# An adaLN block with latent attention on eight cores: all tokens loaded, normalised and turned ahead of the modulation sections, and the last chunk of each section summed on TensorE

## The chip, the cores and the metric

The kernel runs on all 8 cores of one Trainium2 chip. Core 4b + t computes the 128 tokens of tile t of sequence b, and no core waits for another. The metric is the device time of the slowest core, in microseconds. Five engines work in each core, each through its own queue in program order: TensorE (PE), VectorE (DVE), ScalarE (ACT), GpSimd (POOL), and SyncE (SP), which here issues every DMA. Engines wait for each other through semaphores.

## The reference

```python
mod = (_silu(L0_c) @ L0_wmod).reshape(2, 6, 1, -1)
sa, ca, ga, sb, cb, gb = (mod[:, 0], ..., mod[:, 5])
ga = (2 * (ga >= 0) - 1) * jnp.maximum(jnp.abs(ga), 0.25)   # gb alike
h = _layernorm(x, axis=-1) * (1 + ca) + sa
x = x + ga * attn(h)        # latent attention, 32 heads
h = _layernorm(x, axis=-1) * (1 + cb) + sb
x = x + gb * ffn(h)         # one linear layer with 8 averaged LoRA pairs
```

x is 2 x 512 x 512 in fp32, L0_wmod is 512 x 3072: six sections of 512 x 512 (`SHIFT_A`, `SCALE_A`, `GATE_A`, `SHIFT_B`, `SCALE_B`, `GATE_B`). In the attention, h times w_qa gives a query latent of 192 and h times w_kva a key latent of 64 and a rotary part of 64. Both latents are normalised by their root mean square. Queries are needed for the core's own 128 tokens, keys for all 512 of its sequence.

## The kernel before

**Tiling.** A core holds its sequence as four tiles of 128 tokens, its own first (`x_own`), the three others behind (`x_rest`). The width 512 is four chunks of 128. Layer norm runs with tokens on partitions; PE then transposes ("turns") the normalised tile, so that channels lie on partitions, in `turn_bank[c]` for chunk c. There the scale and the shift of a channel are per-partition scalars, `mod_col`, and one instruction per chunk makes `h_t`.

**The modulation columns.** A section's column is the sum over four chunks k of its rows times `s_col[:, k]`, the silu of c, summed also over partitions. DVE makes the sum over k (`sum_chunk`: L667 for k = 0, L668 for the others) in `mod_sum`; PE sums over partitions with matmuls whose result is one column wide (`mod_columns`, L343). For the left half of `SCALE_A` ACT multiplies each chunk (L968), POOL adds two of them (L1157) and PE adds the rest by accumulation (L430). DVE sums the right half, in pieces of 128 columns, and all of `SHIFT_A` in pieces of 256.

**The stretch ahead of the scores.** SP loads c, the own tokens and the identity, then eight pieces of 256 KB for `SCALE_A` and `SHIFT_A` (L300), the three other token tiles (L302), the latent weights in two parts, group 0 of the heads, tables, and `GATE_A`. PE keeps its clock up with 16 matmuls on ones (`keep_warm`, L395), turns the own tile (L419), makes the columns, computes the own tile's query latent (L442) and keys (L399), turns the three other tiles, multiplies group 0's weights (`absorb(0)`, L357 and L358), turns the query latent (L451), then computes the keys of tiles 1 to 3, the queries of group 0 and the first scores (L479). DVE computes the statistics of tiles 1 to 3 (L675, L678) behind the modulation sums, and normalises tiles 2 and 3 (L714); ACT takes the square root (L947) and normalises tile 1 (L952). ACT and DVE make h_t of the own tile's 128 tokens first (L957), and of the other 384 after they are turned (L957, L773).

**The slots.** Behind it run 32 slots, one per head, each with one head's scores, the maximum and exponential of it, and older heads' transposes, values and output products. The order is written out by hand. `SUMMED_IN` names for each later section the slot at whose end DVE adds each of the four chunks; −2 and −1 are two places ahead of slot 0. `absorbed_low` (L722, L724) is DVE's half of splitting an absorbed weight, on which PE's next absorb waits.

## Time and profile before

| what | value |
|---|---|
| three executions | 176.3, 177.51 (median), 178.69 us |
| the profiled execution: span of its slowest core, 7 | 173.2 us |
| its spans over the eight cores | 170.4 to 173.2 us |
| PE busy on core 7 | 158.2 us, 91% of the span |
| DVE, ACT, POOL busy | 75%, 60%, 52% |
| chain that ended last | PE 64%, DVE 19%, DMA 5% |
| DMA | 27.48 MB, 159 GB/s on average |

The span runs from the first to the last instruction of a core. The times of the executions hold what lies around it as well; of the profiled execution itself the page gives the span alone, and the median of the three executions stands 4.3 us above it. Busy shares are averages over the whole; in this kernel the first 36 us, ahead of the scores, are another stage than the slots, with other waits.

### The profile page before, as it was taken

The page shows a single profiled execution, that of the slowest core. Times are in us where ns is not written, and L with a number is a line of the kernel's source. Part 1 is how long each engine was busy: PE and PEld are TensorE (multiplying, and loading weights), DVE is VectorE, ACT ScalarE, POOL GpSimd, SP SyncE. Part 2 cuts the span into 40 slices and gives each one's busy share as a digit, 9 for nine tenths or more (in the row PEclk, how much of TensorE's full clock was granted, in tenths as well). Part 3 has the DMA queues.
Part 4 walks back from the last instruction along what each step waited for, and adds up shares of the span by engine and source line. Part 5 has one row for each costly group of instructions (what it writes and reads, how often), then busy time and mean ns, then how long its engine had stood idle before and what let it go on. Part 6 is the DMA issues. An engine that isn't in the chain of part 4 may idle for free.

```text
span 173.2 us, 2700 instructions; the slowest of 8 cores (170.4 to 173.2 us)
## 1 busy us (share of the span) xinstructions
PE 158.2 (91%) x879; PEld 129.4 (75%) x879; DVE 130.5 (75%) x267; ACT 103.5 (60%) x236; POOL 90.2 (52%) x93
## 2 busy tenths in 40 slices
PE   7936999999899997899979989999999999999594
PEld 7935999766678676677868768687788877789494
DVE  2195636996978589976898599889789899579812
ACT  6240645576676689546764765886976878770300
POOL 1010032644584738554865756757748787659800
PEclk9995579999999999789999999999999999999879
DMA  5899889999653910083254300792679805200001
GB/s 78 141 376 303 265 290 272 336 257 358 219 195 62 325 58 0 0 182 121 45 202 142 163 2 0 150 316 83 250 134 349 303 0 212 91 0 4 0 2 61
DMA packets 11726, 27.48 MB, mean 159 GB/s; under 512 B 1728, under 2 KB 3392, under 8 KB 10560
## 3 DMA queue, kind: packets, MB, share of 16 engines
q1 hardware_dynamic: 11712, 27.30, 51.1%
q8 instruction: 7, 0.11, 0.3%
q14 instruction: 7, 0.06, 0.1%
HBM read 27.04 MB, written 0.26 MB: 158 GB/s over the span
## 4 chain that ended last, share of the span: by engine, by line
PE 64%; DVE 19%; DMA 5%; ACT 4%; issue 3%; SPq 3%
PE ps L509 8%; DMA wm_a<-in_w_mod 5%; PE ps L495 5%; PE ps L357 5%; PE ps L479 4%; PE ps L358 4%; PE ps L538 4%; PE ps L482 3%; PE ps L485 3%; DVE q_sin L736 3%; PE ps L540 3%; PE ps L523 3%; PE ps L539 3%; PE ps L399 2%; PE ps L638 2%
## 5 line engine op out<-in xcount | busy, mean ns | idle before, releaser
L1196 POOL TENSOR_TENSOR wo_lo<-wo_in,wo_hi 128x512 fp32r<-128x512 f32 x29 | 38.8, 1339 | 17.4 <-ACT wo_hi L1057 17.4
L1204 POOL TENSOR_TENSOR probs<-probs,row_rec 128x512 f32<-128x512 f32 x25 | 26.0, 1040 | 26.5 <-DVE row_rec L837 26.0
L869 DVE TENSOR_REDUCE neg_max<-ps 128x1 f32<-128x512 f32 x32 | 21.8, 682 | 10.2 <-PE ps L485 10.2
L1095 ACT ACTIVATE probs<-ps,neg_max 128x512 f32<-128x512 f32 x32 | 22.0, 689 | 12.0 <-DVE neg_max L869 11.8
L1077 ACT ACTIVATE pt_hi<-ps 128x512 fp32r<-128x512 f32 x32 | 19.2, 600 | 10.1 <-PE ps L495 9.7
L846 DVE TENSOR_TENSOR pt_lo<-ps,pt_hi 128x512 fp32r<-128x512 f32 x32 | 21.9, 686 | 2.7 <-ACT pt_hi L1077 2.4
L1057 ACT ACTIVATE wo_hi<-wo_in 128x512 fp32r<-128x512 f32 x32 | 19.9, 629 | 0.1
L495 PEld LDWEIGHTS ps<-ident,probs 128*128 128x128 f32 x128 | 15.9, 141 | 5.0 <-DVE probs L840 0.7
L495 PE MATMUL ps<-ident,probs 128*128 128x128 f32 x128 | 19.2, 272 | 0.2 <-DVE pt_lo L846 0.2
L479 PE MATMUL ps<-kt_hi,q_hi 128*128 128x512 f32 x32 | 14.4, 451 | 0.0
L538 PE MATMUL ps<-wo_hi,v_lo 128*128 128x512 f32 x28 | 12.3, 438 | 2.3 <-issue 2.2
L395 PE MATMUL ps<-ones 128*128 128x128 f32 x66 | 13.1, 372 | 1.0 <-POOL eps_ln L1153 1.0
L1163 POOL TENSOR_TENSOR wl<-rope_in,wh 128x256 fp32r<-128x256 f32 x8 | 5.8, 729 | 15.1 <-ACT wh L983 15.1
L357 PE MATMUL ps<-wq_in 128*128 128x64 f32 x64 | 13.2, 288 | 0.6 <-DVE wh L724 0.6
L668 DVE SCALAR_TENSOR_TENSOR mod_sum<-wm,s_col,mod_sum 128x512 f32<-128x512 f32 x12 | 12.8, 1062 | 0.4
L482 PE MATMUL ps<-kt_hi,q_lo 128*128 128x512 f32 x32 | 12.9, 402 | 0.0
L485 PE MATMUL ps<-kt_lo,q_hi 128*128 128x512 f32 x32 | 12.8, 400 | 0.0
L395 PEld LDWEIGHTS ps<-ones 128*128 128x128 f32 x66 | 12.0, 278 | 1.0 <-POOL eps_ln L1153 1.0
L357 PEld LDWEIGHTS ps<-wq_in 128*128 128x128 f32 x64 | 9.8, 188 | 2.7 <-DVE wh L724 0.8
L540 PE MATMUL ps<-wo_hi,v_hi 128*128 128x512 f32 x28 | 11.3, 402 | 0.0
L539 PE MATMUL ps<-wo_lo,v_hi 128*128 128x512 f32 x28 | 11.0, 393 | 0.0
L358 PE MATMUL ps<-wq_in 128*64 128x64 f32 x64 | 10.5, 246 | 0.0
(164 smaller groups left out, 349.7 us busy)
## 6 DMA issues: line engine op xcount, KB each, us to landing
wo_in<-in_wo_pack SPq DMA_DIRECT2D x8, 1024.0 KB, 7.6
wq_in<-in_wq_pack SPq DMA_DIRECT2D x8, 512.0 KB, 6.8
wm<-in_w_mod SPq DMA_DIRECT2D x16, 256.0 KB, 6.8
wm_a<-in_w_mod SPq DMA_DIRECT2D x8, 256.0 KB, 7.3
rope_in<-in_rope_pack SPq DMA_DIRECT2D x8, 256.0 KB, 7.2
wv_in<-in_wv_pack SPq DMA_DIRECT2D x8, 256.0 KB, 4.0
w_ffn_sb<-in_w_ffn SPq DMA_DIRECT2D x1, 1024.0 KB, 10.8
x_rest<-in_x SPq DMA_DIRECT2D x3, 256.0 KB, 9.5
```

The costliest lines, as they stand in the source:

```text
L357: mm(bank[:, h * P:h * P + KVR], wq_in[:, g % RAW_WQ, h, 0:P], w_k, start=True, stop=True)
L395: mm(bank[:, 0:P], ones[:, :], ones[:, :], start=True, stop=True)
L479: mm(bank[:, :], q_hi[:, g % 2, cols], kt_hi[:, :], start=True, stop=False)
L495: last = turn(t_bank[i % 2][:, j * P:(j + 1) * P], probs[:, i % PROBS, j * P:(j + 1) * P], ident[:, :])
L538: mm(o_bank[:, :], lo[:, cols], wo_hi[:, r, :], start=(m == 0), stop=False)
L846: v.tensor_tensor(pt_lo[:, g % 2, :, h, :], t_bank[i % 2][:, :].rearrange("p (j q) -> p j q", q=P), pt_hi[:, g % 2, :, h, :].bitcast(fp32) ...
L869: v.reduce_max(neg_max[:, i % PROBS:i % PROBS + 1], s_bank[i % 2][:, :], AX_X, negate=True).then_inc(max_ready, 1)
L1057: a.activation(wo_hi[:, m % WO_RING, :], wo_in[:, m // GH % 2, m % GH, :], ACT.Copy).then_inc(wo_hi_ready, 1)
L1077: a.activation(pt_hi[:, g % 2, :, h, :], t_bank[i % 2][:, :].rearrange("p (j q) -> p j q", q=P), ACT.Copy).then_inc(t_hi_ready, 1)
L1095: a.activation(probs[:, i % PROBS, :], s_bank[i % 2][:, :], ACT.Exp, bias=neg_max[:, i % PROBS:i % PROBS + 1], accum_out=row_sum[:, i % PR ...
L1196: gp.tensor_tensor(wo_lo[:, m % WO_RING, :], wo_in[:, m // GH % 2, m % GH, :], wo_hi[:, m % WO_RING, :].bitcast(fp32), ALU.subtract).then_ ...
L1204: gp.tensor_tensor(probs[:, n % PROBS, :], probs[:, n % PROBS, :], row_rec[:, n % PROBS:n % PROBS + 1].broadcast_to((P, S)), ALU.mult).the ...
```

## The change

Tokens: SP loads the three other tiles right behind the identity, ahead of the eight pieces of modulation rows. DVE, ACT and PE do the statistics, normalisation and turning of all tiles ahead of any modulation work. The latent weights come in one load; group 1's weights are loaded ahead of `GATE_A`.

Columns: for both sections DVE sums chunks 0 to 2, 512 wide, and PE takes the last chunk as it was loaded, with `s_col[:, 3]` as the moving column, then adds the sum of the three (`early_columns`). Each section has its own bank. ACT and POOL take no part.

h_t: one instruction for all 512 tokens of a chunk, chunks 0 and 1 on DVE, 2 and 3 on ACT; the query latent takes the chunks in the order 0, 2, 1, 3, and the keys of tiles 0 and 1 follow ahead of `absorb(0)`. Around it ACT and DVE handle the first keys ahead of group 0's absorbed weights. `GATE_A`'s four chunks are summed in slots 1, 2, 3 and 4. The names of semaphores and the counts waited for follow. The diff, cut to its core:

```diff
@@ -25,6 +25,7 @@
 
 WARM_UP = 16
 KEEP_WARM = 3
+CHUNKS = 0, 2, 1, 3
 KEEP_WARM_EARLY = 4
...
@@ -47,7 +48,7 @@
 
 SUM_AT = {GATE_A: 0, SHIFT_B: 1, GATE_B: 2, SCALE_B: 0}
 
-SUMMED_IN = {GATE_A: (-2, -1, 0, 0), SHIFT_B: (10, 11, 11, 12), GATE_B: (15, 15, 18, 18), SCALE_B: (23, 26, 30, 31)}
+SUMMED_IN = {GATE_A: (1, 2, 3, 4), SHIFT_B: (10, 11, 11, 12), GATE_B: (15, 15, 18, 18), SCALE_B: (23, 26, 30, 31)}
...
@@ -295,21 +295,20 @@
             sp.dma_start(c_in[:, :], c_col).then_inc(ld_c, 16)
             sp.dma_start(x_own[:, :], x[0:P, :]).then_inc(ld_x[0], 16)
             sp.dma_start(ident[:, :], ident_in).then_inc(ld_ident, 16)
+            for t in range(1, KT):
+                sp.dma_start(x_rest[:, t - 1, :], x[t * P:(t + 1) * P, :]).then_inc(ld_x[t], 16)
             for place, section in enumerate((SCALE_A, SHIFT_A)):
                 for k in range(HC):
                     sp.dma_start(wm_a[:, place, k, :], w_mod[section, :, k, :]).then_inc(ld_mod[section][k], 16)
-            for t in range(1, KT):
-                sp.dma_start(x_rest[:, t - 1, :], x[t * P:(t + 1) * P, :]).then_inc(ld_x[t], 16)
-            sp.dma_start(w_l[:, :, 0:QR], w_lat[:, :, 0:QR]).then_inc(ld_lat_q, 16)
-            sp.dma_start(w_l[:, :, QR:LAT], w_lat[:, :, QR:LAT]).then_inc(ld_lat_k, 16)
+            sp.dma_start(w_l[:, :, :], w_lat).then_inc(ld_lat, 16)
             load_wq(0)
             sp.dma_start(gq[:, :], g_lat_q).then_inc(ld_gain, 16)
             sp.dma_start(gk[:, :], g_lat_k.partition_broadcast(P)).then_inc(ld_gain, 16)
             sp.dma_start(ropek[:, :, :, :], rope_k).then_inc(ld_rope, 16)
             sp.dma_start(ropeq[:, :, :], rope_q).then_inc(ld_rope, 16)
+            load_wq(1)
             load_mod(GATE_A, 0)
-            for g in range(1, RAW_WQ):
-                load_wq(g)
+            load_wq(2)
...
@@ -419,41 +418,41 @@
                     last = turn(turn_bank[c][:, t * P:(t + 1) * P], xn[:, t, c * P:(c + 1) * P], ident[:, :])
                 last.then_inc(turned, 1)
 
...
+            def early_columns(place, section):
+
+                bank = mod_bank[place]
+                chunk = [slice(n * P, (n + 1) * P) for n in range(HC)]
+                pe.wait_ge(ld_mod[section][HC - 1], 16)
+                for n in range(HC):
+                    mm(bank[:, n:n + 1], wm_a[:, place, HC - 1, chunk[n]], s_col[:, HC - 1:HC], start=(n == 0), stop=False)
+                pe.wait_ge(early_summed, place + 1)
+                for n in range(HC):
+                    last = mm(bank[:, n:n + 1], mod_sum[:, place, chunk[n]], ones[:, 0:1], start=False, stop=(n == HC - 1))
+                last.then_inc(mod_done, 1)
+
             turn_tokens(0)
             keep_warm(KEEP_WARM_EARLY)
-
-            pe.wait_ge(scale_act, HC)
-            pe.wait_ge(scale_added, 1)
-            for n in range(HC // 2):
-                cols = slice(n * P, (n + 1) * P)
-                for k, part in enumerate((mod_sum[:, 0, cols], wm_a[:, 0, 2, cols], wm_a[:, 0, 3, cols])):
-                    mm(mod_bank[:, n:n + 1], part, ones[:, 0:1], start=(k == 0), stop=(k == HC - 2))
-            pe.wait_ge(scale_summed, 2)
-            for n in range(HC // 2, HC):
-                mm(mod_bank[:, n:n + 1], mod_sum[:, 0, n * P:(n + 1) * P], ones[:, 0:1], start=True, stop=True)
-            keep_warm(KEEP_WARM)
-            pe.wait_ge(mod_summed, 2)
-            mod_columns(mod_bank, HC, 1).then_inc(mod_done, 1)
-
-            keep_warm(KEEP_WARM)
-            pe.wait_ge(ld_lat_q, 16)
-            for c in range(HC):
-                pe.wait_ge(own_modulated, c + 1)
-                last = mm(q_lat_bank[:, 0:QR], h_t[:, c, 0:P], w_l[:, c, 0:QR], start=(c == 0), stop=(c == HC - 1))
-            last.then_inc(q_lat_done, 1)
-            pe.wait_ge(ld_lat_k, 16)
-            key_latents(0)
             for t in range(1, KT):
                 turn_tokens(t)
+            pe.wait_ge(silu_ready, 1)
+            early_columns(0, SCALE_A)
+            keep_warm(KEEP_WARM_EARLY)
+            early_columns(1, SHIFT_A)
+            keep_warm(KEEP_WARM)
+            pe.wait_ge(ld_lat, 16)
+            for n, c in enumerate(CHUNKS):
+                pe.wait_ge(h_dve if c < 2 else h_act, c % 2 + 1)
+                last = mm(q_lat_bank[:, 0:QR], h_t[:, c, 0:P], w_l[:, c, 0:QR], start=(n == 0), stop=(n == HC - 1))
+            last.then_inc(q_lat_done, 1)
+            key_latents(0)
+            key_latents(1)
             absorb(0)
             pe.wait_ge(q_tok_ready, 1)
             for j in range(2):
                 last = turn(q_bank[:, j * P:(j + 1) * P], q_tok[:, j * P:(j + 1) * P], ident[:, :])
             last.then_inc(q_lat_turned, 1)
-            pe.wait_ge(rest_act, 2)
-            pe.wait_ge(rest_dve, 2)
-            for t in range(1, KT):
-                key_latents(t)
+            key_latents(2)
+            key_latents(3)
             query(0, 0)
             query(0, 1)
...
@@ -689,23 +688,6 @@
 
             norm_tokens(0)
             norm_scales(0)
-            dve.wait_ge(silu_ready, 1)
-
-            for section, place, first_col, done in ((SCALE_A, 0, H // 2, scale_summed), (SHIFT_A, 1, 0, mod_summed)):
-                width = (H - first_col) // 2
-                for k in range(HC):
-                    dve.wait_ge(ld_mod[section][k], 16)
-                    for n in range(2):
-                        cols = slice(first_col + n * width, first_col + (n + 1) * width)
-                        if k > 0:
-                            dve.wait_ge(dve_step, chain[0] - 1)
-                        last = sum_chunk(place, wm_a[:, place, k, cols], k, cols)
-                        if k < HC - 1:
-                            last.then_inc(dve_step, 1)
-                            chain[0] += 1
-                        else:
-                            last.then_inc(done, 1)
-                            dve.wait_ge(dve_step, chain[0])
             norm_tokens(1)
 
             norm_scales(1)
@@ -713,6 +695,14 @@
             for t in range(2, KT):
                 v.tensor_scalar(xn[:, t, :], tokens(t), mv[:, t, 0:1], rs[:, t:t + 1],
                                 ALU.subtract, ALU.mult).then_inc(xn_dve, 1)
+            dve.wait_ge(silu_ready, 1)
+            for place, section in enumerate((SCALE_A, SHIFT_A)):
+                for k in range(HC - 1):
+                    dve.wait_ge(ld_mod[section][k], 16)
+                    last = sum_chunk(place, wm_a[:, place, k, :], k)
+                    if k < HC - 2:
+                        link(last)
+                last.then_inc(early_summed, 1)
...
@@ -760,27 +750,19 @@
                         sum_chunk(SUM_AT[section], wm[:, k, :], k).then_inc(chunk_summed if k < HC - 1 else mod_summed, 1)
 
 
+            dve.wait_ge(turned, KT)
+            dve.wait_ge(mod_ready, 2)
+            for c in range(2):
+                v.tensor_scalar(h_t[:, c, :], turn_bank[c][:, :], mod_col[:, 0, c:c + 1],
+                                mod_col[:, 1, c:c + 1], ALU.mult, ALU.add).then_inc(h_dve, 1)
+
             dve.wait_ge(q_nrm, 1)
             link(v.tensor_scalar(nrm[:, 0:1], nrm[:, 0:1], QR ** -0.5 / SCALING, EPS_RMS / SCALING, ALU.mult, ALU.add))
             link(v.reciprocal(rms[:, 0:1], nrm[:, 0:1]))
             v.tensor_scalar(q_tok[:, 0:QR], q_lat_bank[:, 0:QR], rms[:, 0:1], None, ALU.mult)
             v.tensor_scalar(q_tok[:, QR:2 * P], q_lat_bank[:, P:QR], rms[:, 0:1], None,
                             ALU.mult).then_inc(q_tok_ready, 1)
-            dve.wait_ge(turned, KT)
-
-            dve.wait_ge(mod_ready, 2)
-            for c in range(2):
-                v.tensor_scalar(h_t[:, c, P:S], turn_bank[c][:, P:S], mod_col[:, 0, c:c + 1],
-                                mod_col[:, 1, c:c + 1], ALU.mult, ALU.add).then_inc(rest_dve, 1)
-
-            dve.wait_ge(mod_done, 1)
-            sum_sections(-2)
...
@@ -952,29 +938,21 @@
                 a.activation(xn[:, n, :], tokens(n), ACT.Identity, scale=rs[:, n:n + 1],
                              bias=shift[:, n:n + 1]).then_inc(xn_act, 1)
 
-            def modulate(chunks, cols, done):
-                for c in chunks:
-                    a.activation(h_t[:, c, cols], turn_bank[c][:, cols], ACT.Identity, scale=mod_col[:, 0, c:c + 1],
-                                 bias=mod_col[:, 1, c:c + 1]).then_inc(done, 1)
-
             deviations(0)
             norm_tile(0)
 
 
-            act.wait_ge(silu_ready, 1)
-            for k in range(HC):
-                act.wait_ge(ld_mod[SCALE_A][k], 16)
-                rows = wm_a[:, 0, k, 0:H // 2]
-                a.activation(rows, rows, ACT.Copy, scale=s_col[:, k:k + 1]).then_inc(scale_act, 1)
+            deviations(1)
+            norm_tile(1)
             act.wait_ge(mod_done, 1)
-            a.activation(mod_col[:, 0, :], mod_bank[:, 0:HC], ACT.Identity, bias=ones[:, 0:1]).then_inc(mod_ready, 1)
-            a.activation(mod_col[:, 1, :], mod_bank[:, HC:2 * HC], ACT.Copy).then_inc(mod_ready, 1)
-            act.wait_ge(turned, 1)
+            a.activation(mod_col[:, 0, :], mod_bank[0][:, 0:HC], ACT.Identity, bias=ones[:, 0:1]).then_inc(mod_ready, 1)
+            act.wait_ge(mod_done, 2)
+            a.activation(mod_col[:, 1, :], mod_bank[1][:, 0:HC], ACT.Copy).then_inc(mod_ready, 1)
+            act.wait_ge(turned, KT)
             act.wait_ge(mod_ready, 2)
-            modulate(range(0, 2), slice(0, P), own_modulated)
-            deviations(1)
-            modulate(range(2, HC), slice(0, P), own_modulated)
-            norm_tile(1)
+            for c in range(2, HC):
+                a.activation(h_t[:, c, :], turn_bank[c][:, :], ACT.Identity, scale=mod_col[:, 0, c:c + 1],
+                             bias=mod_col[:, 1, c:c + 1]).then_inc(h_act, 1)
...
@@ -1036,11 +1005,18 @@
                 act.wait_ge(k_turned, k + 1)
                 a.activation(kt_hi[:, keys], kt_bank[k][:, 0:2 * P], ACT.Copy).then_inc(kt_hi_ready, 1)
 
+            rope_high(0)
             square_keys(0)
+            absorbed_high(0)
+            act.wait_ge(ld_gain, 32)
+            act.wait_ge(q_lat_turned, 1)
...
@@ -1151,11 +1127,6 @@
 
             gp.memset(ones[:, :], 1.0).then_inc(ones_ready, 1)
             gp.memset(eps_ln[:, :], EPS_LN).then_inc(ones_ready, 1)
-            part = [wm_a[:, 0, k, 0:H // 2] for k in range(HC)]
-            total = mod_sum[:, 0, 0:H // 2]
-            pool.wait_ge(scale_act, 2)
-            gp.tensor_tensor(total, part[0], part[1], ALU.add).then_inc(scale_added, 1)
-
```

Three places in the order of instructions. First SP, behind the identity, before and now (`x_rest` tokens, `wm_a` modulation rows, `w_l` latent weights):

```order
L297 DMA ident<-in_ident_in 128x128
L300 DMA wm_a<-in_w_mod 128x512 x8
L302 DMA x_rest<-in_x 128x512 x3
L303 DMA w_l<-in_w_lat 128x4x192
L304 DMA w_l<-in_w_lat 128x4x128
L278 DMA wq_in<-in_wq_pack 128x1024
```

```order
L297 DMA ident<-in_ident_in 128x128
L299 DMA x_rest<-in_x 128x512 x3
L302 DMA wm_a<-in_w_mod 128x512 x8
L303 DMA w_l<-in_w_lat 128x1280
L278 DMA wq_in<-in_wq_pack 128x1024
```

The three token tiles moved from behind eight loads to ahead of them, and two loads became one.

Second PE, from the own tile's transposes to the first latents, before:

```order
L395 MATMUL ps<-ones 128x128 x4
L430 MATMUL ps<-ones,mod_sum 128x1
L430 MATMUL ps<-ones,wm_a 128x1 x2
L430 MATMUL ps<-ones,mod_sum 128x1
L430 MATMUL ps<-ones,wm_a 128x1 x2
L433 MATMUL ps<-ones,mod_sum 128x1 x2
L395 MATMUL ps<-ones 128x128 x3
L343 MATMUL ps<-ones,mod_sum 128x1 x4
L395 MATMUL ps<-ones 128x128 x3
L442 MATMUL ps<-w_l,h_t 128x192 x4
L399 MATMUL ps<-w_l,h_t 128x128 x4
L419 MATMUL ps<-ident,xn 128x128 x12
```

and now:

```order
L394 MATMUL ps<-ones 128x128 x4
L418 MATMUL ps<-ident,xn 128x128 x12
L427 MATMUL ps<-s_col,wm_a 128x1 x4
L430 MATMUL ps<-ones,mod_sum 128x1 x4
L394 MATMUL ps<-ones 128x128 x4
L427 MATMUL ps<-s_col,wm_a 128x1 x4
L430 MATMUL ps<-ones,mod_sum 128x1 x4
L394 MATMUL ps<-ones 128x128 x3
L445 MATMUL ps<-w_l,h_t 128x192 x4
L398 MATMUL ps<-w_l,h_t 128x128 x8
```

The twelve transposes moved from behind the latents to ahead of the columns, each section's columns are eight matmuls (seen as L427 and L430 of the new kernel), and four keep-warm matmuls stand between the sections instead of three.

Third DVE, in slots 1 and 2, from one absorbed weight's split to q_lo (L869, now L855, is the maximum of the scores), before:

```order
L722 TENSOR_TENSOR wl<-ps,wh 128x4x64
L724 TENSOR_TENSOR wh<-ps,wh 64x4x64
L837 RECIPROCAL row_rec<-row_sum 128x1
L869 TENSOR_REDUCE neg_max<-ps 128x1
L722 TENSOR_TENSOR wl<-ps,wh 128x4x64
L724 TENSOR_TENSOR wh<-ps,wh 64x4x64
L837 RECIPROCAL row_rec<-row_sum 128x1
L745 TENSOR_TENSOR q_lo<-ps,q_hi 128x512
```

and now:

```order
L712 TENSOR_TENSOR wl<-ps,wh 128x4x64
L714 TENSOR_TENSOR wh<-ps,wh 64x4x64
L666 TENSOR_SCALAR mod_sum<-wm,s_col 128x512
L823 RECIPROCAL row_rec<-row_sum 128x1
L855 TENSOR_REDUCE neg_max<-ps 128x1
L712 TENSOR_TENSOR wl<-ps,wh 128x4x64
L714 TENSOR_TENSOR wh<-ps,wh 64x4x64
L667 SCALAR_TENSOR_TENSOR mod_sum<-wm,s_col,mod_sum 128x512
L823 RECIPROCAL row_rec<-row_sum 128x1
L735 TENSOR_TENSOR q_lo<-ps,q_hi 128x512
```

One chunk of GATE_A (L666) stands now behind slot 1's absorbed weights and one (L667) behind slot 2's; the two that ended slot 0 are gone from there.

## Rows read from the trace of the kernel before

**Rows 1.** Spans and granted TensorE clock of two cores, as a share of full speed.
```profile
core 2: 170.4 us, clock 0.959
...
core 7: 173.2 us, clock 0.951
```

**Rows 2.** Timeline of PE, first scores: core 2, then core 7 (start us, us, what).
```profile
33.65 0.47 PE L479 MATMUL ps<-kt_hi,q_hi 128*128 128x512 f32 x1
...
36.26 0.47 PE L479 MATMUL ps<-kt_hi,q_hi 128*128 128x512 f32 x1
```

**Rows 3.** Chain of waits, core 7, in order of time (start us, us, what).
```profile
6.14 9.52 DMA wm_a<-in_w_mod
...
16.08 0.49 DVE mod_sum L668
...
23.91 1.31 PE ps L419 x12
```

**Rows 4.** Timeline of PE, core 7, 7 to 22 us.
```profile
7.63 1.06 PE L395 MATMUL ps<-ones 128*128 128x128 f32 x8
11.39 0.38 PE L430 MATMUL ps<-ones,mod_sum 128*128 128x1 f32 x2 [2.71 <-ACT wm_a L968]
...
13.26 1.63 PE L395 MATMUL ps<-ones 128*128 128x128 f32 x6
16.62 1.87 PE L343 MATMUL ps<-ones,mod_sum 128*128 128x1 f32 x8 [1.72 <-DVE mod_sum L668]
18.34 1.63 PE L395 MATMUL ps<-ones 128*128 128x128 f32 x6
19.77 2.81 PE L442 MATMUL ps<-w_l,h_t 128*128 128x192 f32 x8
```

**Rows 5.** Core 7 by stretches: us, PE busy (rows), granted clock, DMA share, GB/s.
```profile
12.00:13.00 1.00, 1.00 (x11) 1.00 1.14 281
13.00:14.00 1.00, 1.00 (x7) 0.57 0.90 293
...
23.00:24.00 1.00, 1.00 (x10) 0.81 0.89 230
```

**Rows 6.** Timeline of ACT, core 7, loading of SCALE_A.
```profile
10.14 0.51 ACT L968 ACTIVATE wm_a<-wm_a,s_col 128x256 f32<-128x256 f32 x1 [0.18 <-DMA wm_a<-in_w_mod]
```

**Rows 7.** Timeline of SP's queue, core 7: issues of modulation rows and tokens.
```profile
2.11 4.80 SPq L300 DMA_DIRECT2D wm_a<-in_w_mod  x8
6.96 1.92 SPq L302 DMA_DIRECT2D x_rest<-in_x  x3
```

**Rows 8.** DMA issues of the page: KB each, us from issue to landing.
```profile
x_rest<-in_x SPq DMA_DIRECT2D x3, 256.0 KB, 9.5
```

**Rows 9.** Timeline of DVE, core 7, 16 to 22 us.
```profile
16.48 2.16 DVE L675 BATCH_NORM_STATS2 stats<-x_rest 128x6 f32<-128x512 f32 x3
18.67 0.31 DVE L678 BATCH_NORM_AGGREGATE mv<-stats 128x2 f32<-128x6 f32 x3
20.03 0.18 DVE L686 RECIPROCAL rs<-sd 128x3 f32<-128x3 f32 x1 [1.05 <-ACT sd L947]
...
20.44 1.00 DVE L714 TENSOR_SCALAR xn<-x_rest,mv,rs 128x512 f32<-128x512 f32 x2
```

**Rows 10.** Timeline of DVE, core 7, 25 to 48 us.
```profile
25.26 1.26 DVE L773 TENSOR_SCALAR h_t<-ps,mod_col 128x384 f32<-128x384 f32 x2 [0.96 <-PE ps L419]
26.68 0.49 DVE L667 TENSOR_SCALAR mod_sum<-wm,s_col 128x512 f32<-128x512 f32 x1 [0.15 <-DMA wm<-in_w_mod]
...
38.71 1.60 DVE L668 SCALAR_TENSOR_TENSOR mod_sum<-wm,s_col,mod_sum 128x512 f32<-128x512 f32 x2
...
45.25 0.42 DVE L724 TENSOR_TENSOR wh<-ps,wh 64x256 fp32r<-64x256 f32 x1
...
47.78 0.69 DVE L745 TENSOR_TENSOR q_lo<-ps,q_hi 128x512 fp32r<-128x512 f32 x1 [0.33 <-ACT q_hi L1007]
```

**Rows 11.** Timeline of PE, core 7: the row that waits for L724.
```profile
47.29 0.43 PE L357 MATMUL ps<-wq_in 128*128 128x64 f32 x2 [0.55 <-DVE wh L724]
```

More of the change, by code:

```diff
@@ L178, in build @@
                              "turned", "mod_done", "mod_ready"))
-        own_modulated, rest_act, rest_dve = (sem(n) for n in ("own_modulated", "rest_act", "rest_dve"))
+        h_act, h_dve = (sem(n) for n in ("h_act", "h_dve"))
         q_lat_done, kv_done, q_squared, k_squared, q_nrm, k_nrm, q_tok_ready, kp_ready, kc_ready = (
@@ L321, in _ @@
                 if g <= 4:
-                    load_mod((SHIFT_B, GATE_B, SCALE_B)[g - 2], g + 1)
+                    load_mod((SHIFT_B, GATE_B, SCALE_B)[g - 2], g - 1)
                 load_wo(g)
@@ L661, in _, with sum_chunk @@
             v.tensor_tensor(s_col[:, :], c_in[:, :], e_col[:, :], ALU.mult).then_inc(silu_ready, 1)
-            def sum_chunk(place, rows, k, cols=slice(0, H)):
-                total = mod_sum[:, place, cols]
+            def sum_chunk(place, rows, k):
+                total = mod_sum[:, place, :]
                 if k == 0:
@@ L803, in _ @@
             norm_keys(0)
-            sum_sections(-1)
+            absorbed_low(0)
+            dve.wait_ge(qlat_hi, 2)
+            for j, (hi, lo) in enumerate(((qa_hi, qa_lo), (qb_hi, qb_lo))):
+                v.scalar_tensor_tensor(lo[:, :], q_bank[:, j * P:(j + 1) * P], gq[:, j:j + 1], hi[:, :].bitcast(fp32),
+                                       ALU.mult, ALU.subtract).then_inc(qlat_lo, 1)
             norm_keys(1)
@@ L1012, in _ @@
             a.activation(nrm[:, 0:1], ssq[:, 0:1], ACT.Sqrt).then_inc(q_nrm, 1)
-            rope_high(0)
-            act.wait_ge(turned, KT)
-            modulate(range(2, HC), slice(P, S), rest_act)
-            absorbed_high(0)
-            act.wait_ge(ld_gain, 32)
-            act.wait_ge(q_lat_turned, 1)
-            for j, hi in enumerate((qa_hi, qb_hi)):
-                a.activation(hi[:, :], q_bank[:, j * P:(j + 1) * P], ACT.Identity,
-                             scale=gq[:, j:j + 1]).then_inc(qlat_hi, 1)
             def square_keys(k):
@@ L1037, in keys_high @@
                 a.activation(kt_hi[:, keys], kt_bank[k][:, 0:2 * P], ACT.Copy).then_inc(kt_hi_ready, 1)
+            rope_high(0)
             square_keys(0)
+            absorbed_high(0)
+            act.wait_ge(ld_gain, 32)
+            act.wait_ge(q_lat_turned, 1)
+            for j, hi in enumerate((qa_hi, qb_hi)):
+                a.activation(hi[:, :], q_bank[:, j * P:(j + 1) * P], ACT.Identity,
+                             scale=gq[:, j:j + 1]).then_inc(qlat_hi, 1)
             square_keys(1)
             copy_query(0, 0)
+            copy_query(0, 1)
             keys_high(0)
-            copy_query(0, 1)
             rope_high(1)
```

22 lines of the change are left out of this document (8 added, 14 removed).

## Prediction

> **What bounds the kernel now.** First the spans of the cores. Core 7 is the slowest at 173.2 us and core 2 the fastest at 170.4, 2.8 less [rows 1]. Then the timeline of PE on both: the first row of the scores starts at 36.26 us on core 7 and at 33.65 on core 2, 2.6 less [rows 2]. From there to the end core 7 takes 136.9 us and core 2 takes 136.8. So what happens ahead of the scores goes into the end one to one, and nothing later takes it back. The change lies almost wholly there.
>
> The chain of waits tells what sets that stretch: the last piece of SHIFT_A's rows takes 9.52 us from its issue at 6.14 to its landing, DVE sums it (L668), and PE turns the sum into columns [rows 3]. In the timeline of PE the reader is to see the stations: L343, the columns of SHIFT_A, starts at 16.62 and runs to 18.49; six keep-warm rows follow from 18.34, and the latents of the own tokens (L442) start at 19.77 [rows 4]. (An fp32 matmul leaves two rows, a transpose one.) From L442 on PE has hardly a gap. Last the granted clock by stretches: 1.00 from 12 to 13 us, 0.57 from 13 to 14, and back within 23 to 24 (0.81), so 1.2 GHz for about 10 us and 2.4 GHz outside them [rows 5]. PE had stood idle 2.71 us before 11.39 and had then done only matmuls of one column, until 13.26 [rows 4]. When the clock came back, keep-warm and latent matmuls had run without a gap since 18.34.
>
> **Prices at either clock** [rows 4]. Sixteen one-column rows took 11.39 to 13.26, 1.87 us, nearly all at 2.4 GHz. Eight took 16.62 to 18.34 at 1.2 GHz, 1.72, so sixteen take 3.44. Eight keep-warm rows: 1.06 at 2.4 GHz; six took 1.43 at 1.2 GHz (18.34 to 19.77), so eight take 1.91. The twelve transposes: 1.31 at 2.4 GHz [rows 3], 2.62 at half of it.
>
> **The change, part by part.**
>
> Loads. SP issued eight pieces of modulation rows from 2.11 and three token tiles from 6.96 [rows 7]. Now the tiles go first and the eight pieces after. All are 256 KB, so I let each landing go by its place in the queue. The third piece of SCALE_A let ACT go on at 10.14 [rows 6]; the third token tile should land there. The last modulation piece lands where the last tile did: three issues from 6.96 to 8.88 and 9.5 us to land [rows 7, 8] give about 17.8, where SHIFT_A's last piece landed at 15.7 [rows 3]. This is 2.1 us later. The latent weights and group 0 keep the same bytes ahead of them.
>
> Tokens. Three statistics took 2.16 us, so one 0.72; the third ends near 10.9. Aggregates take 0.31; ACT's root lies between them and the reciprocal, 1.05 us there, but behind other work of ACT, which is gone, so I take 0.45; the two small rows take 0.41, a tile's normalisation on ACT or two on DVE 1.0 at most [rows 9]. Tile 1 is ready at 12.9. So PE, which ended its eight keep-warm rows at 8.69 [rows 4], stands idle 4.2 us, longer than the 2.71 after which the clock fell. I take the clock at 1.2 GHz from 13.1 on, as before.
>
> PE's queue is now the term that counts. Ahead of the columns of SHIFT_A stand, in the order of the program: twelve transposes (12.9 to 15.3: 0.1 of it at full speed), sixteen one-column rows for SCALE_A (3.44, to 18.8), eight keep-warm rows (1.91, to 20.7), and sixteen rows for SHIFT_A (3.44, to 24.1). The columns end at 24.1 and not at 18.5: **+5.6 us**. Nothing else is late in this sum: DVE sums three chunks after its tiles are done near 13.1, 0.49 and twice 0.8 us [rows 10], by 15.2; SHIFT_A's last piece is there at 17.8, and PE comes to it at 20.7. The change takes 0.88 us of DVE's sums from behind the last landing and puts eight rows more of PE there.
>
> To L442. Before, L442 started 1.28 us after the columns ended. Now three keep-warm matmuls stand between, 1.43 at 1.2 GHz. They hide h_t, 512 tokens wide on DVE and ACT at once: two of 384 took 1.26 [rows 10], so one of 512 about 0.85, behind a copy of mod_col. **+0.1**.
>
> Behind L442. The twelve transposes no longer stand there: **−1.3** [rows 3]. The other rows up to the scores are the same, in another order; keys of tiles 0 and 1 come together. The clock came back 4.9 us after the columns ended and I take the same again, so L442 is slow in both: 0. On DVE the first two sums of GATE_A go (0.49 at 26.68 and one of the next line), but DVE stood waiting beside them, so 0. Token tile 0 needs no more than before.
>
> Score slots. GATE_A's chunks now end slots 1, 2, 3 and 4 instead of two ahead of the scores and two in slot 0, where both took 1.60 [rows 10] in a wait for PE. In slot 1 the 0.49 lies behind L724 (45.25) and ahead of the next two, for which PE's row at 47.29 waited 0.55 [rows 10, 11]: it is paid. In slot 2 the 0.8 lies ahead of q_lo at 47.78, with 0.33 idle before it; PE has an absorb and scores to do meanwhile. From below 0, from above 0.49 and three times 0.8, 2.9 in all; I take **+0.5**, since only one of the four lies in PE's chain. SP's load of SHIFT_B waits for GATE_A's last chunk, now the end of slot 4; its first chunk is summed in slot 10, and the values' and output weights queued behind it are those of group 2: 0.
>
> Sum: 5.6 + 0.1 − 1.3 + 0.5 = +4.9 us. The profiled span of 173.2 becomes 178.1. The three executions of before took 176.3 to 178.7, the median, 177.5, lies 4.3 above the profiled span. I carry that distance: 177.5 + 4.9 = **182.4 us**, 2.8% slower. A measurement of this kernel can tell about 2% (3.6 us) from no change.
>
> **The rivals.**
>
> The transposes bring the clock back. They run without a gap, after the fall, as keep-warm rows did before the clock rose. Against it: they are short of the 4.9 us that passed before. If the clock is 2.4 GHz from their end (15.3), SCALE_A's rows end at 17.2, the keep-warm rows at 18.2; after so many one-column rows it falls again, as at 13, and SHIFT_A's take 3.44, to 21.6: +3.1 in place of +5.6. Time 179.9, within 2%. Chance 0.15, since all eight cores must have it. The Trainium skill (TensorE: Matmul & The Clock Gate, Part 4: PE-mode transpose) says that a transpose does not count as a busy PE in the way that a matmul does; by that rule this rival falls and the sum stays 182.4. No row here settles it, since before the transposes ran at a clock already restored.
>
> PE stays at 2.4 GHz throughout: on the other side. It decides if the idle time ahead of the transposes is short enough, that is if the tiles are ready near 11 and not 12.9. Then SHIFT_A's columns start when its sum is there, at 18.2, and end at 20.1: +1.6. Three keep-warm rows no longer cover h_t, 1.1 from there: −0.2. The eight rows of L442 run in 1.4 instead of 2.8, the first keys save 0.4. In all 1.6 − 0.2 − 1.3 − 1.4 − 0.4 + 0.5 = −1.2, 176.3 us, a little faster. For it: before, PE kept its clock for 4 us after 8.69. Against: the tokens' chain is 2.7 us behind its third landing whatever the DMA does. Chance 0.08.
>
> The sums in the slots cost their upper end and the clock comes back one stretch later (L442 and its keys wholly slow, +1.5): +4.9 + 2.4 + 1.5 = 8.8, 186.3 us. Chance 0.07. For it: DVE rows beside POOL took longer than alone, 0.8 here and there.
>
> That the load order changes nothing is no way out: PE's queue costs the 5.6 even if SHIFT_A's last piece lands at 15.7.
>
> **How the numbers follow.** My case has 0.70; its own range is 181.0 to 184.2 (token landings half a microsecond either way, the clock's return 1 us, slots 0 to 1.2). With most of the first rival and without the ends of the others the range is 179.5 to 184.8. Slower by over 2% (above 181.1): 0.65 of my 0.70 and the last rival's 0.07, 0.72. Within 2%: the first two rivals and 0.05 of mine, less a little, 0.25. Faster by over 2%: 0.03, for a full clock together with slots that cost nothing.
>
> **What would show it.** In the profile after: twelve transposes starting near 13 with over 4 us idle ahead of them; the granted clock at 0.50 over both groups of one-column rows; L343's successor ending near 24; no wait for DMA or DVE ahead of SHIFT_A's columns; L442's successor at 25.5, first scores near 40.6; the rest of the span 137 us. Columns that end before 22 or a clock of 1.00 under them would prove it wrong; so would a stretch behind the scores that is over 2 us longer.

## The result, and the profile after

The changed kernel took 179.43 us (median of 4 executions, 179.2 to 180.0); the kernel before, beside it, 178.1 (176.3 to 179.3). The ratio is 1.014, 95% interval [1.007, 1.020]: slower, by 0.014 of 178.1, or 2.4 us (the medians alone differ by 1.3, the means by 1.6), and less than the 2% named in the prediction, which the interval just takes in. So the event that the forecast held for 0.72, slower by over 2%, did not come in. The forecast was 182.4, range 179.5 to 184.8. The time lies just under the range's lower end by its median, and inside by its slowest execution alone; the sign is as forecast, the size about half (2.4 of 4.9). Two later chips gave more between the means, 3.9 and 3.7 us, but ratios of 1.019 and 1.009. Executions in which the cores of one die or both ran at a lower granted clock and longer, and those over 1.5% above the fastest, are left out of these means and of all below; the rest are called undisturbed.

In the profiled execution, the spans and mean granted clocks of two cores:

```profile
core 1: 177.9 us, clock 0.952
...
core 4: 172.7 us, clock 0.970
```

The slowest span rose by 4.7 us against [rows 1]. The timeline of PE on core 1, the slowest, answers [rows 4] (start us, us, what, idle before and releaser):

```profile
8.33 1.06 PE L394 MATMUL ps<-ones 128*128 128x128 f32 x8
11.87 1.53 PE L418 MATMUL ps<-ident,xn 128*128 128x128 f32 x12 [2.48 <-ACT xn L938]
16.72 1.02 PE L427 MATMUL ps<-s_col,wm_a 128*128 128x1 f32 x8 [3.32 <-DMA wm_a<-in_w_mod]
17.60 1.81 PE L430 MATMUL ps<-ones,mod_sum 128*128 128x1 f32 x8
19.27 2.05 PE L394 MATMUL ps<-ones 128*128 128x128 f32 x8
21.12 1.71 PE L427 MATMUL ps<-s_col,wm_a 128*128 128x1 f32 x8
22.69 1.85 PE L430 MATMUL ps<-ones,mod_sum 128*128 128x1 f32 x8
24.39 1.63 PE L394 MATMUL ps<-ones 128*128 128x128 f32 x6
25.81 2.56 PE L445 MATMUL ps<-w_l,h_t 128*128 128x192 f32 x8
...
40.75 0.47 PE L478 MATMUL ps<-kt_hi,q_hi 128*128 128x512 f32 x1 [0.21 <-ACT kt_hi L1006]
```

SHIFT_A's columns end at 24.5 (forecast 24.1, before 18.5), the latents start at 25.8 (25.5), the scores at 40.8 (40.6). But PE had waited 3.32 us for a piece of SCALE_A, which the forecast had as landed. The granted clock by stretches (us, PE busy and rows, clock, DMA share, GB/s), beside [rows 5]:

```profile
12.00:13.00 1.00, 1.00 (x10) 1.00 0.92 248
16.00:17.00 1.00, 0.28 (x3) 1.00 0.90 290
17.00:18.00 1.00, 1.00 (x10) 0.83 0.95 380
18.00:19.00 1.00, 1.00 (x6) 0.50 1.05 357
27.00:28.00 1.00, 1.00 (x5) 0.55 1.22 221
```

It fell at 17.7 on this core, not at 13, and came back at 27.9. DVE on the same core shows two landings: the third token tile sooner than the forecast's 10.14, and the first piece of SHIFT_A so late that DVE stood idle for it.

```profile
9.12 0.69 DVE L674 BATCH_NORM_STATS2 stats<-x_rest 128x6 f32<-128x512 f32 x1 [0.16 <-DMA x_rest<-in_x]
...
17.70 0.49 DVE L666 TENSOR_SCALAR mod_sum<-wm_a,s_col 128x512 f32<-128x512 f32 x1 [3.72 <-DMA wm_a<-in_w_mod]
```

Core 4, with 2.4 GHz until 19.1, shows what the kernel does when both clock and DMA are kind: columns end at 19.7.

```profile
12.91 1.02 PE L427 MATMUL ps<-s_col,wm_a 128*128 128x1 f32 x8
13.79 1.03 PE L430 MATMUL ps<-ones,mod_sum 128*128 128x1 f32 x8
14.69 1.14 PE L394 MATMUL ps<-ones 128*128 128x128 f32 x8
17.53 1.05 PE L427 MATMUL ps<-s_col,wm_a 128*128 128x1 f32 x8 [1.71 <-DMA wm_a<-in_w_mod]
```

It too waits, for SHIFT_A's last piece, until 17.5. The mean of the eight cores' column ends went from 17.6 to 22.9; the earliest after, 19.7, is later than the latest before, 18.5. In two later profiled executions of the changed kernel the mean was 21.3 and 21.0, and the earliest 18.6 in both.

### The profile page after: what moved, and what is told of

The parts are those of the page before. It is cut to its first block, busy times and chain, and to the rows that moved or that the text cites. A ratio compares the mean times of both kernels' runs of the same rounds, so it can differ in the third digit from the quotient of the medians.

```text
span 177.9 us, 2691 instructions; the slowest of 8 cores (172.7 to 177.9 us)
## 1 busy us (share of the span) xinstructions
PE 159.3 (90%) x889; PEld 130.2 (73%) x889; DVE 129.7 (73%) x257; ACT 100.4 (56%) x228; POOL 88.7 (50%) x92
## 4 chain that ended last, share of the span: by engine, by line
PE 66%; DVE 16%; DMA 7%; ACT 4%; issue 4%; SPq 2%
PE ps L508 8%; DMA wm_a<-in_w_mod 7%; PE ps L494 6%; PE ps L356 5%; PE ps L357 4%; PE ps L478 4%; PE ps L537 3%; PE ps L484 3%; PE ps L481 3%; PE ps L522 3%; PE ps L539 3%; PE ps L538 3%; DVE q_sin L726 3%; PE ps L394 2%; PE ps L637 2%
## 5 line engine op out<-in xcount | busy, mean ns | idle before, releaser
L1167 POOL TENSOR_TENSOR wo_lo<-wo_in,wo_hi 128x512 fp32r<-128x512 f32 x29 | 38.1, 1317 | 15.7 <-ACT wo_hi L1033 15.7
L855 DVE TENSOR_REDUCE neg_max<-ps 128x1 f32<-128x512 f32 x32 | 21.8, 681 | 9.2 <-PE ps L484 9.2
L1033 ACT ACTIVATE wo_hi<-wo_in 128x512 fp32r<-128x512 f32 x32 | 20.1, 630 | 1.1 <-DMA wo_in<-in_wo_pack 1.0
L494 PE MATMUL ps<-ident,probs 128*128 128x128 f32 x128 | 19.6, 277 | 0.2 <-DVE pt_lo L832 0.2
L667 DVE SCALAR_TENSOR_TENSOR mod_sum<-wm,s_col,mod_sum 128x512 f32<-128x512 f32 x12 | 13.6, 1132 | 0.4
L394 PE MATMUL ps<-ones 128*128 128x128 f32 x68 | 12.4, 350 | 1.0 <-POOL eps_ln L1129 1.0
L394 PEld LDWEIGHTS ps<-ones 128*128 128x128 f32 x68 | 11.4, 258 | 1.0 <-POOL eps_ln L1129 1.0
```

What stands on the lines that cost most here:

```text
L394: mm(bank[:, 0:P], ones[:, :], ones[:, :], start=True, stop=True)
L494: last = turn(t_bank[i % 2][:, j * P:(j + 1) * P], probs[:, i % PROBS, j * P:(j + 1) * P], ident[:, :])
L855: v.reduce_max(neg_max[:, i % PROBS:i % PROBS + 1], s_bank[i % 2][:, :], AX_X, negate=True).then_inc(max_ready, 1)
L1033: a.activation(wo_hi[:, m % WO_RING, :], wo_in[:, m // GH % 2, m % GH, :], ACT.Copy).then_inc(wo_hi_ready, 1)
L1167: gp.tensor_tensor(wo_lo[:, m % WO_RING, :], wo_in[:, m // GH % 2, m % GH, :], wo_hi[:, m % WO_RING, :].bitcast(fp32), ALU.subtract).then_ ...
```

## The experiments

Three groups, each on its own chip beside the kernel before. Means over undisturbed executions (their number), us; "mean span" is over all eight cores, which scatters less than the slowest. The ratio is that reported with each run. It is not the quotient of the two means, and the two part most on the third chip: for the changed kernel there the means give 1.021 and the reported ratio is 1.009, with an interval that does not hold 1.021. So differences of the means are good for what comes first and what second, and less for their last microsecond; the mean span, where the changed kernel stands 2.9 and 2.8 us above the kernel before on two chips, is steadier. The last two kernels rest on two executions each.

| kernel | time | before, same chip | ratio [interval] | mean span | before |
|---|---|---|---|---|---|
| changed | 180.1 (6) | 176.2 (14) | 1.019 [1.013, 1.026] | 175.3 | 172.3 |
| no keep-warm between | 179.5 (6) | 176.2 | 1.015 [1.009, 1.022] | 174.9 | 172.3 |
| all chunks on DVE | 178.6 (6) | 176.2 | 1.010 [1.004, 1.016] | 174.5 | 172.3 |
| gaps filled | 178.6 (9) | 176.2 | 1.013 [1.009, 1.017] | 174.6 | 172.3 |
| GATE_A in slot 0 | 179.4 (6) | 177.1 (13) | 1.011 [1.005, 1.017] | 175.1 | 173.0 |
| before, tokens first | 179.7 (6) | 177.1 | 1.013 [1.007, 1.019] | 175.8 | 173.0 |
| before, gaps filled | 177.4 (4) | 177.1 | 1.000 [0.993, 1.006] | 172.7 | 173.0 |
| before, last chunk on PE | 177.2 (9) | 177.1 | 1.002 [0.997, 1.007] | 174.0 | 173.0 |
| changed, third chip | 179.7 (8) | 175.9 (6) | 1.009 [1.004, 1.015] | 175.1 | 172.3 |
| tokens first, third chip | 179.0 (8) | 175.9 | 1.012 [1.004, 1.020] | 175.2 | 172.3 |
| both, third chip | 180.3 (2) | 175.9 | 1.013 [0.999, 1.026] | 176.7 | 172.3 |
| changed, all but landing | 178.6 (2) | 175.9 | 1.015 [1.000, 1.031] | 173.5 | 172.3 |

**The changed kernel again.** No edit.

> The changed kernel as it is, in five rounds beside the kernel before. Theory A (the kernel before differs from one execution to the next by 3 us in its stretch ahead of the scores, and the execution profiled was a short one; the changed kernel is held by PE's queue and differs less): the spans of the slowest core lie between 177 and 178 in each execution of the changed kernel and scatter from 173 to 177 before; the medians differ by 1.5 to 3.5 us. Theory B (what lies around the span is smaller in the changed kernel, 2.1 us against 4.3): the slowest spans of before lie near 173 in each execution, and time less span is 4 us there and 2 us here.

Time less slowest span was 2.1 to 2.2 us in every execution of both kernels. The undisturbed slowest spans scattered from 173.2 to 175.8 before and 177.4 to 178.7 after. Theory A holds in that; B is refuted. The medians of the undisturbed executions differ by 4.2, over A's band.

**No keep-warm between the sections.**

```diff
             early_columns(0, SCALE_A)
-            keep_warm(KEEP_WARM_EARLY)
             early_columns(1, SHIFT_A)
```

> The changed kernel without the four keep-warm matmuls between SCALE_A's and SHIFT_A's columns. Theory A (PE's queue sets the end of the columns, at 1.2 GHz either way): 1.9 us off the changed kernel's time on the slow cores, 177.5, SHIFT_A's columns starting right behind SCALE_A's; where SHIFT_A's last piece lands later than that, near 19, less. Theory B (the keep-warm matmuls hold the clock): no gain or 1 to 2 us slower, with L442's successor at 1.2 GHz for longer.

It gained 0.6 us of time and 0.3 of mean span, not 1.9; the executions of the two kernels overlap (178.7 to 180.5 here, 179.5 to 180.8 with the matmuls), so even the 0.6 is not clear of their scatter. Core 1:

```profile
14.74 1.03 PE L430 MATMUL ps<-ones,mod_sum 128*128 128x1 f32 x8
19.56 1.86 PE L427 MATMUL ps<-s_col,wm_a 128*128 128x1 f32 x8 [3.79 <-DMA wm_a<-in_w_mod]
```

Free at 15.7, PE waits 3.8 us for SHIFT_A's last piece. What the queue gave up, the landing took, here and by 0.5 to 2.1 us on three more cores. Neither theory as written: the clock did not suffer, and the queue is only one of two limits nearly level.

**All chunks on DVE.**

```diff
-                for n in range(HC):
-                    mm(bank[:, n:n + 1], wm_a[:, place, HC - 1, chunk[n]], s_col[:, HC - 1:HC], start=(n == 0), stop=False)
...
-                for k in range(HC - 1):
+                for k in range(HC):
```

> The changed kernel with the last chunk of both sections summed on DVE again, so that PE makes each section's columns from four matmuls and not eight. Theory A (PE's queue is the cost): PE's two groups of columns are 1.7 us shorter each; DVE's last sum adds 0.8 behind each landing; SHIFT_A's columns end 1.5 to 3 us sooner than in the changed kernel, time 176.5 to 178. Theory B (the landing of SHIFT_A's last piece is the cost): the end moves 0.9 sooner at most, or later, and the time stays within 0.5 us of the changed kernel.

1.5 us of time and 0.8 of mean span came back. That is neither theory: 178.6 is above A's 176.5 to 178, and SHIFT_A's columns ended 0.7 us sooner on average (21.3 to 20.6), which is within B's 0.9, while B's time, within 0.5 us of the changed kernel, missed too. Core 1, where PE now waits for DVE's sum behind each landing:

```profile
14.87 1.02 PE L427 MATMUL ps<-ones,mod_sum 128*128 128x1 f32 x8 [1.51 <-DVE mod_sum L664]
18.70 1.87 PE L427 MATMUL ps<-ones,mod_sum 128*128 128x1 f32 x8 [1.80 <-DVE mod_sum L664]
```

**Gaps filled.**

```diff
             turn_tokens(0)
-            keep_warm(KEEP_WARM_EARLY)
+            keep_warm(16)
             for t in range(1, KT):
                 turn_tokens(t)
+            keep_warm(12)
             pe.wait_ge(silu_ready, 1)
```

> The changed kernel with sixteen keep-warm matmuls in place of four behind the own tile's transposes, and twelve more ahead of SCALE_A's columns. Theory A (the clock falls because PE stands idle ahead of the transposes and again ahead of SCALE_A's columns): the clock stays at 2.4 GHz at least to 17 us on every core, SCALE_A's columns take 1.9 us and not 3.4, the span of the slowest core is 1 to 3 us shorter, 175 to 177. Theory B (the one-column matmuls bring the clock down whatever stands ahead of them): it falls near 17 to 20 us on every core, SHIFT_A's columns and the latents are as slow as in the changed kernel, and the time is within 1 us of it.

The clock stayed at 2.4 GHz to 18.7 us or longer on all eight cores, on three of them throughout. The time fell by 1.5 us. Theory A; that it fell later on five is B's part. Core 3, the slowest, shows what is left:

```profile
17.02 1.14 PE L394 MATMUL ps<-ones 128*128 128x128 f32 x8
20.69 1.87 PE L427 MATMUL ps<-s_col,wm_a 128*128 128x1 f32 x8 [2.53 <-DMA wm_a<-in_w_mod]
22.42 1.84 PE L430 MATMUL ps<-ones,mod_sum 128*128 128x1 f32 x8
```

Here PE waits for SHIFT_A's last piece, to 20.7, and the clock fell at 18.8, inside the wait. Only core 1 waited for it besides, by 0.2 us. On cores 0, 4 and 7, at 2.4 GHz throughout, the columns ended at 20.1 to 20.9 without a wait, behind the matmuls that had been added.

**GATE_A in slot 0.** `SUMMED_IN` reads `GATE_A: (0, 0, 0, 0)`.

> The changed kernel with all four chunks of GATE_A summed at the end of slot 0, none in slots 1 to 4. Theory A (the first chunk in slot 1 lies in PE's chain and costs 0.5 us): from the first scores to the end of the span 0.3 to 0.5 us less than the 137.1 to 137.6 of the changed kernel's cores, and 0.3 to 0.5 us off the time. Theory B (chunks in slots 1 to 4 are free, and four in a row in slot 0, 2.8 us, delay the maximum of slot 1 instead): 0.5 to 1.5 us more from the first scores to the end.

The changed kernel's row that answers to [rows 11], on core 1, and then this kernel's on core 0:

```profile
52.16 0.43 PE L356 MATMUL ps<-wq_in 128*128 128x64 f32 x2 [0.95 <-DVE wh L714]
```

```profile
51.32 0.43 PE L356 MATMUL ps<-wq_in 128*128 128x64 f32 x2 [0.55 <-DVE wh L714]
```

The wait is 0.94 to 0.95 on all eight cores of the changed kernel, and 0.55 to 0.56 on all eight of this one, as before: 0.4 us, the chunk in slot 1. Theory A, as a wait. In the span it does not stand out: from the first scores to the end six cores took 136.9 to 137.8 us, beside 137.1 to 137.6, and there was no run of the changed kernel on this chip for the time.

**Tokens loaded first.**

```diff
+            for t in range(1, KT):
+                sp.dma_start(x_rest[:, t - 1, :], x[t * P:(t + 1) * P, :]).then_inc(ld_x[t], 16)
             for place, section in enumerate((SCALE_A, SHIFT_A)):
...
-            for t in range(1, KT):
-                sp.dma_start(x_rest[:, t - 1, :], x[t * P:(t + 1) * P, :]).then_inc(ld_x[t], 16)
```

> The kernel before with only the load order changed: the three token tiles ahead of the modulation rows. The order of DVE, ACT and PE stays. Theory A (landings go by place in the queue, and the kernel before is held by SHIFT_A's last piece): SHIFT_A's columns start about 2 us later, near 18 to 19, and the span is 1.5 to 2.5 us longer, with the clock at 1.2 GHz for longer still on some cores. Theory B (PE's queue alone makes the change slow, a landing 2 us later is hidden): within 0.5 us of the kernel before.

2.6 us of time, 2.8 of mean span, with PE's order untouched. Theory A, and above its band. DVE on core 4, and then PE on it:

```profile
20.03 0.88 DVE L668 SCALAR_TENSOR_TENSOR mod_sum<-wm_a,s_col,mod_sum 128x256 f32<-128x256 f32 x2 [1.15 <-DMA wm_a<-in_w_mod]
```

```profile
20.96 1.86 PE L343 MATMUL ps<-ones,mod_sum 128*128 128x1 f32 x8 [1.19 <-DVE mod_sum L668]
```

SHIFT_A's last piece lets DVE go on at 20.0, where in [rows 3] it landed at 15.7, so L343 starts at 21.0 and not 16.6.

**The kernel before, gaps filled.** `keep_warm(14)` for 4 behind the own tile, `keep_warm(10)` for 3 behind SCALE_A's columns.

> The kernel before with fourteen keep-warm matmuls in place of four behind the own tile's transposes and ten in place of three behind SCALE_A's columns. Theory A (idle time behind the own tile brings the clock down, and the slow stretch from 13 to 23 costs the kernel before as well): the clock stays at 2.4 GHz on most cores, SHIFT_A's columns take 0.9 us and not 1.7, L442 1.5 and not 2.8; 1 to 2.5 us off, 174 to 175.5. Theory B (one-column matmuls bring it down anyway, or the landing of w_l holds L442 where it is): within 0.5 us of the kernel before.

No gain in time. The clock stayed up through the columns and the latents on four cores (on one of them, core 2, it fell at 30.9), and SHIFT_A's columns had their short duration there and L442 took 1.6 to 1.7 us, as A says, but core 6 waited elsewhere:

```profile
19.50 1.57 PE L442 MATMUL ps<-w_l,h_t 128*128 128x192 f32 x8 [1.30 <-DMA w_l<-in_w_lat]
...
32.27 0.43 PE L357 MATMUL ps<-wq_in 128*128 128x64 f32 x2 [1.32 <-DMA wq_in<-in_wq_pack]
```

B's second half holds: the landings of the latent weights and of group 1's weights stand right behind the slow clock.

**SHIFT_A's last chunk on PE, in the kernel before.** DVE sums three chunks of SHIFT_A; PE does, for each column:

```diff
+                mm(mod_bank[:, HC + n:HC + n + 1], wm_a[:, 1, HC - 1, cols], s_col[:, HC - 1:HC], start=True, stop=False)
+                last = mm(mod_bank[:, HC + n:HC + n + 1], mod_sum[:, 1, cols], ones[:, 0:1], start=False, stop=True)
```

> The kernel before with only SHIFT_A's last chunk taken from DVE and summed on PE, as the change does. Theory A (at 1.2 GHz eight one-column rows take 1.7 us, more than the 0.9 us of sums that they save behind the landing): columns end 0.8 us later, span and time 0.5 to 1 us longer. Theory B (the saved wait for DVE counts for more): 0.3 to 0.9 us shorter.

Mean span 1.0 us longer, time 0.2: what lies around the span was 1.8 us here and not 2.1 to 2.2, for a reason that I don't know. By spans theory A.

**On the third chip.** The changed kernel and the kernel before with tokens first, unedited copies of the above; the two edits to the kernel before together; and the changed kernel with all chunks on DVE and keep-warm matmuls in the gaps (16, 12 and 8).

> The changed kernel once more, to stand beside the next three on one chip. So far: +3.9 us against the kernel before on one chip, with the load order alone at +2.6 on another. Theory A (the load order is about two thirds of the loss, the last chunk on PE with PE's queue the rest): 3.0 to 4.2 us above the kernel before, 0.8 to 1.6 above the next run. Theory B (the two chips differ, the load order is all of it): no more than 0.5 above the next run.

> The kernel before with only the three token tiles loaded first, on the same chip as the changed kernel. Theory A: 2.2 to 2.9 us above the kernel before and 0.8 to 1.6 below the changed kernel. Theory B: as slow as the changed kernel.

The changed kernel is 0.7 us above tokens first in time and level in mean span (175.1 and 175.2). That is B's side by spans and between the theories by time: by the means the load order alone accounts for 3.0 of 3.7 us, and for all of the mean span. The reported ratios even put tokens first above the changed kernel (1.012 and 1.009), so no loss beyond the load order is shown on this chip.

> The kernel before with the token tiles loaded first and SHIFT_A's last chunk summed on PE. Theory A (the two costs add, since the chunk's sum stands behind the later landing): 0.2 to 1 us above the kernel with the tokens first alone. Theory B (with the landing late PE has waited anyway and the saved sum on DVE pays): 0.3 to 0.9 us below it.

Mean span 1.5 above tokens first: the costs add, theory A, on two executions only.

> The changed kernel with the last chunk summed on DVE again and with keep-warm matmuls in every gap (sixteen behind the own tile, twelve ahead of SCALE_A's columns, eight between the sections). Both of PE's own costs are gone, the load order stays. Theory A (what is left is the late landing of SHIFT_A's rows): PE waits for DVE's last sum ahead of SHIFT_A's columns on most cores, the time stays 1 to 2.5 us above the kernel before. Theory B (PE's queue and clock were all): within 0.5 us of the kernel before or below it.

In the profiled execution the granted clock was 0.81 on six cores from 25.1 to 26.1 us on, so only what stands ahead of that is read. There PE ran at full clock on core 1:

```profile
19.76 1.05 PE L427 MATMUL ps<-ones,mod_sum 128*128 128x1 f32 x8 [1.09 <-DVE mod_sum L665]
20.68 0.91 PE L394 MATMUL ps<-ones 128*128 128x128 f32 x6
22.09 1.54 PE L443 MATMUL ps<-w_l,h_t 128*128 128x192 f32 x8 [0.50 <-DVE h_t L754]
```

and the clock by stretches shows where it went down, to 0.81, which is neither 1.2 nor 2.4 GHz:

```profile
24.00:25.00 1.00, 1.00 (x11) 1.00 0.94 289
26.00:27.00 1.00, 1.00 (x8) 0.83 0.96 350
60.00:61.00 1.00, 1.00 (x9) 0.81 1.02 252
```

Its columns still end at 19.6 to 20.8 on all cores, against 16.7 to 18.5 before. On cores 1 and 7 they stand behind the sum of a late piece. On the six others PE waits for nothing: core 0, the end of DVE's sums, and then PE, which comes to a sum that has been ready since 17.4 only at 19.0, behind sixteen rows of keep-warm matmuls:

```profile
15.09 2.32 DVE L665 SCALAR_TENSOR_TENSOR mod_sum<-wm_a,s_col,mod_sum 128x512 f32<-128x512 f32 x3
```

```profile
17.13 2.03 PE L394 MATMUL ps<-ones 128*128 128x128 f32 x16
19.00 0.95 PE L427 MATMUL ps<-ones,mod_sum 128*128 128x1 f32 x8
```

So the expected wait came on two cores and not on most, and the matmuls that keep the clock up are themselves a cost of PE's queue. The two undisturbed executions are 2.6 us above the kernel before, 1.2 by mean span, near theory A's time; the run does not part what the landing costs from what these matmuls cost.

## Why the prediction was right in its sign and wrong in its size

**The base to which the sum was added.** The sum of +4.9 was made against the profiled span, and the profiled span rose by 4.7. It was then carried to the median, 4.3 us above that span, as if this lay around every span. It doesn't: 2.1 to 2.2 us do. The profiled execution of before then took some 175.3 us (an estimate, 173.2 and 2.1), less than each of the four beside the changed kernel, which spread over 3 us; the changed kernel's four lay within 0.9. This is the step that failed in size, by 2.2 us. The forecast span of 178.1 and the 2.1 us around it, 180.2, would have stood, but in part by luck: over the undisturbed executions the slowest span was 173.8 to 174.9 before, not 173.2, and on the two chips that have both kernels it rose by 3.9 and 3.8 us, not 4.9. So the base was short and the sum long by about as much.

**+5.6 for PE's queue.** This is the term that was too long, and its path was the forecast's only on some cores. On the first chip the columns end 6.0 us later on the slowest core (18.5 to 24.5) and 5.3 on average; in the two later executions the average is 3.7 and 3.5 above the one trace of before. Of the 24 cores of these three executions 9 were at 1.2 GHz for the whole of 15 to 16 us, as forecast for all. The forecast had the tiles ready at 12.9 behind 4.2 us of idle time; the transposes started at 11.5 to 12.6, behind 1.5 to 4.3. And it had no wait for DMA. On the slowest core of the profiled execution the columns ended at 24.5 behind a full clock until 17.7 and a wait of 3.3 us for SCALE_A: that this stands next to the forecast's 24.1 is luck. On 10 of the 24 cores PE waited for SHIFT_A's last piece, which came between 16.3 and 19.5 us where the forecast had the one number 17.8. I also wrote that PE's queue costs the 5.6 even if that piece lands at 15.7. The runs say that the load order alone costs 2.6 to 3.0 us with the queue as it was, and that 1.9 us taken out of the queue return 0.6 at most. Two limits stood nearly level, and the sum named one. The changed kernel with the old load order was not run, so what its queue alone would cost stays open.

**The last chunk on PE.** With sixteen rows for eight at 1.2 GHz it costs 1.0 to 1.5 us of mean span added to the kernel before (the 1.5 from two executions), and 0.8 are returned when it is undone; the forecast's rows give 0.8 (1.72 more on PE, 0.88 less on DVE).

**−1.3 for the transposes, and nothing for the rest.** From the start of the latents to the end of the span the eight cores took 153.0 us on average before and 152.3 to 152.4 in the three executions after. With the 0.4 of the slots taken off this is about −1.0: right in kind, a little less than forecast.

**+0.5 for the slots.** 0.4 as a wait on every core, and from the first scores to the end 136.8 us on average before and 137.3 after. Right.

**The clock.** "At 1.2 GHz from 13 on" held on five of eight cores of the profiled execution. On cores 1, 4 and 7 it fell at 17.7 to 19.1. The rival in which the transposes bring the clock back, which I held for 0.15 and for a matter of all eight cores at once, happens core by core. Core 4 of the changed kernel on the third chip, PE, then the clock:

```profile
11.53 2.82 PE L418 MATMUL ps<-ident,xn 128*128 128x128 f32 x12 [3.55 <-ACT xn L938]
14.15 1.18 PE L427 MATMUL ps<-s_col,wm_a 128*128 128x1 f32 x8
```

```profile
11.00:12.00 1.00, 0.47 (x2) 0.61 0.94 361
12.00:13.00 1.00, 1.00 (x7) 0.50 1.08 387
13.00:14.00 1.00, 1.00 (x7) 0.50 1.06 379
14.00:15.00 1.00, 1.00 (x9) 0.69 1.16 310
15.00:16.00 1.00, 1.00 (x11) 1.00 0.94 336
```

After 3.55 us of idle time PE had nothing but twelve transposes at 1.2 GHz and the first one-column rows, and the clock rose at 14.6, 0.3 us behind the transposes' end. The same is in cores 0 and 6 there and in three cores of two other executions, 0.1 to 0.7 us behind the end. Core 2 of the same execution did not get it back:

```profile
11.96 2.82 PE L418 MATMUL ps<-ident,xn 128*128 128x128 f32 x12 [3.93 <-ACT xn L938]
```

```profile
15.00:16.00 1.00, 1.00 (x7) 0.50 1.04 407
```

The Trainium skill (TensorE: Matmul & The Clock Gate, Part 4: PE-mode transpose) says that a transpose does not count as a busy PE in the way that a matmul does. Core 2 goes as that says; the six cores go against it for fp32 transposes, and there the measurement decides. What parts them is not known.

Nor was the slowest core always one at 1.2 GHz from 13 on. In the first execution (core 1) and in the second (core 5) it was at 2.4 GHz until 17.7 and 17.8 and waited 3.3 and 2.5 us for a landing; only in the third (core 2) did it go by the forecast's path, at 1.2 GHz and without a wait. The measured 179.4 to 180.1 is nearer to the first rival's 179.9 than to the forecast's 182.4, but that too is luck, since the 4.3 us of the wrong base stand in both. The rival of a full clock throughout did not occur. Where I forced it, a landing held one core by 2.5 us in one run and two cores by 0.7 and 1.1 in the other, and on the rest the added matmuls stood ahead of the columns, so what a full clock without them would be worth is not shown.

A few cores of the changed kernel and its variants ran from the first scores to the end in 135.2 to 135.7 us and not 137. On the four of them in the changed kernel itself the first scores came 16.0 to 16.3 us behind the start of the latents, on the other cores of the same two executions 14.7 to 15.7; from that start to the end they took 151.5 to 151.8 us, the others 151.8 and more. So what they gain behind the first scores they had mostly lost ahead of them. Why is open.
